# Attention outputs turned in 32x32 blocks on VectorE, output weights loaded in that row order, identity products for the query stacks

## What was changed

The outputs are turned by VectorE in 32x32 blocks straight out of PSUM (OC, PV2), divided, and turned back in blocks (TA); the units TO, TA and TO2 of TensorE go. All OC, TA and PV2 are now on VectorE (before, ScalarE had six OC and three TA). The blocks leave the features in another row order, so Wo1 and Wo2 are loaded in that order, as four transfers in place of two. QM and QM2 no longer select the query halves again, 4 and 16 products of 128 columns, but bring the stacked queries in by one product with the identity, of 256 and 512 columns. The warming ahead of one TA goes. At the end the epsilon of the RMS norm is squared along with the row, so GpSimd does one operation less for each tile; the last product is halved between VectorE and ScalarE; the bias of LS goes first. The three plans are written anew with the units that are left: TO and TA of VectorE stand about where they stood, OC, which took turns with the exponentials, now takes turns with the maxima of the scores. The core of it:

```diff
             for t, n in ((wo1, "Wo1"), (wo2, "Wo2")):
-                eng.dma_start(t[:, :, :], chunks(a[n])).then_inc(w_in["wo"], 16)
+                for c in range(NC):
+                    eng.dma_start(t[:, c, :], a[n][P * c:P * c + P, :].rearrange("(g m) n -> m g n", g=2)).then_inc(w_in["wo"], 16)
...
-        WARM = {("tops", 0): 3, ("TA", 1, 0, 0): 2, ("O", 1, 0): 2, ("T2", 1): 2, ("T3", 1): 2, ("LT", 1): 2, ("LV", 1): 1}
+        WARM = {("tops", 0): 3, ("O", 1, 0): 2, ("T2", 1): 2, ("T3", 1): 2, ("LT", 1): 2, ("LV", 1): 1}
...
+            alone(eng.memset(y_eps[:, :, D:D + 1], RMS_EPS ** 0.5 * D ** 0.5))
...
                 eng.wait_ge(l_sq, i + 1)
-                root(ss1[:, i:i + 1], rms[:, i:i + 1], ms[:, i:i + 1], 1.0 / D, RMS_EPS)
+                alone(eng.tensor_tensor(rms[:, i:i + 1], ms[:, i:i + 1], minus_half[:, 0:1], ALU.pow))
+                eng.sem_inc(root_ready, 1)
...
-                for q in range(HP):
-                    p = pair_of(G, q)
-                    o, cut = p // HG, slice(P * i, P * i + P)
-                    for half, src in (("h", qhi), ("l", qlo)):
-                        eng.matmul(ps[:, bank(u, q), 0:P], selector(p, "q", half), src[:, o, cut], start=(half == "h"), stop=False)
+                eng.matmul(ps[:, bank(u), 0:HP * P], identh, qst[:, HP * G:HP * G + HP, P * i:P * i + P], start=True, stop=False)
                 eng.wait_ge(m_ready, k + 1)
                 for q in range(HP):
-                    mm_ = eng.matmul(ps[:, bank(u, q), 0:P], m_cols[:, k % 2, q, :], identh, start=False, stop=True)
+                    mm_ = eng.matmul(ps[:, bank(u), P * q:P * q + P], m_cols[:, k % 2, q, :], identh, start=False, stop=(q == HP - 1))
                 return mm_
...
-            def TO(u):
-
-                _, k = u
-                eng.wait_ge(out_copied, k + 1)
-                return eng.transpose(ps[:, bank(u), 0:P], outT[:, k % 2, :], ident)
-
-            def TA(u):
-                _, i, n, c = u
-                eng.wait_ge((att_done, att2_done)[n], (GROUPS, NC)[n] * i + (GROUPS // NC, 1)[n] * (c + 1))
-                return eng.transpose(ps[:, bank(u), 0:P], att[:, n, i, P * c:P * c + P], ident)
-
             def O(u):
                 _, i, n = u
-                eng.wait_ge(w_in["wo"], 32)
+                eng.wait_ge(w_in["wo"], 32 * NC)
                 for c in range(NC):
-                    emptied(eng, ("TA", i, n, c))
+                    eng.wait_ge(attT_done[n], NC * i + c + 1)
                     mm_ = eng.matmul(ps[:, bank(u), 0:D], attT[:, n, i, c, :], (wo1, wo2)[n][:, c, :], start=(c == 0), stop=(c == NC - 1))
...
-            def q2_stack(u, with_max):
+            def Q2S(u):
                 _, i, o = u
-                for pair in range(HG // 2):
-                    for j in (2 * pair, 2 * pair + 1):
-                        for half, src in (("h", q2hi), ("l", q2lo)):
-                            mm_ = eng.matmul(ps[:, bank(u, j % 2), P * pair:P * pair + P], selector(HG * o + j, "q", half), src[:, i, o, :],
-                                             start=(half == "h"), stop=(half == "l" and not with_max))
-                    if with_max:
-                        eng.wait_ge(m2_ready, NC * i + o + 1)
-                        for j in (2 * pair, 2 * pair + 1):
-                            mm_ = eng.matmul(ps[:, bank(u, j % 2), P * pair:P * pair + P], m2_cols[:, i, HG * o + j, :], identh, start=False, stop=True)
-                return mm_
-
-            def Q2S(u):
-                emptied(eng, ("Q2P", u[1]))
-                return q2_stack(u, False)
+                emptied(eng, ("Q2P", i))
+                for j in range(HG):
+                    mm_ = product(ps[:, bank(u), P * j:P * j + P], halves(HG * o + j, "q", q2hi[:, i, o, :], q2lo[:, i, o, :]))
+                return mm_
...
             def QM2(u):
-                return q2_stack(u, True)
+                _, i, o = u
+                eng.matmul(ps[:, bank(u), :], identh, q2st[:, i, HG * o:HG * o + HG, :], start=True, stop=False)
+                eng.wait_ge(m2_ready, NC * i + o + 1)
+                for j in range(HG):
+                    mm_ = eng.matmul(ps[:, bank(u), P * j:P * j + P], m2_cols[:, i, HG * o + j, :], identh, start=False, stop=(j == HG - 1))
...
-            def TO2(u):
-                _, i, o = u
-                emptied(eng, ("PV2", i, o))
-                for g in range(2):
-                    mm_ = eng.transpose(ps[:, bank(u), P * g:P * g + P], out2T[:, i, 2 * o + g, :], ident)
...
             def LS(u):
                 _, i = u
+                out = ps[:, bank(u), 0:CTX]
+                emptied(eng, ("L1G",))
+                eng.matmul(out, ones[0:1, :], g1[0:1, NC, :], start=True, stop=False)
                 eng.wait_ge(x3_ready[i], 1)
-                emptied(eng, ("L1G",))
-                return product(ps[:, bank(u), 0:CTX], [(x3T[:, i, c, :], g1[:, c, :]) for c in range(NC)] + [(ones[0:1, :], g1[0:1, NC, :])])
+                for c in range(NC):
+                    mm_ = eng.matmul(out, x3T[:, i, c, :], g1[:, c, :], start=False, stop=(c == NC - 1))
+                return mm_
...
-            def OC(u):
-                _, k = u
-                eng.wait_ge(pv_full, 2 * k + 2)
-                if k >= 2:
-                    eng.wait_ge(att_done, k - 1)
-                eng.activation(outT[:, k % 2, :], ps[:, PV, P * (k % 2):P * (k % 2) + P], ACT.Copy).then_inc(out_copied, 1)
...
+                else:
+                    eng.wait_ge(w_done, 1)
+                    eng.wait_ge(root_ready, LAST_ROOT + 1)
+                    eng.activation(y[:, i, LAST_CUT:D], yw[:, i, LAST_CUT:D], ACT.Copy, scale=rms[:, i:i + 1]).then_inc(l_last[i], 1)
...
+                eng.activation(sq[:, i, :], y_eps[:, i, :], ACT.Square, scale=D ** -0.5, accum_out=ms[:, i:i + 1]).then_inc(l_sq, 1)
...
 
-            def divided(u, out, v, r, done):
-
-                filled(eng, u)
-                link(eng.reciprocal(r, v[:, :, DH]))
-                eng.tensor_tensor(out, v[:, :, 0:DH], r.unsqueeze(2).to_broadcast([P, out.shape[1], DH]), ALU.mult).then_inc(done, 1)
+            def divided(out, v, r, done):
+
+                link(eng.reciprocal(r, v[..., DH]))
+                eng.tensor_tensor(out, v[..., 0:DH], r.unsqueeze(len(r.shape)).to_broadcast(list(out.shape)), ALU.mult).then_inc(done, 1)
 
             def TO(u):
                 _, k = u
                 i, G = divmod(k, GROUPS)
-                out = att[:, 0, i, HG * DH * G:HG * DH * G + HG * DH].rearrange("p (h d) -> p h d", h=HG)
-                divided(u, out, ps[:, bank(u), 0:P].rearrange("p (h d) -> p h d", h=HG), rec[:, k % 2, :], att_done)
-                eng.wait_ge(att_done, k + 1)
-                eng.sem_inc(slot_of(u), 1)
+                eng.wait_ge(out_copied, k + 1)
+                of = slice(P * (G // 2), P * (G // 2) + P)
+                out = att[:, 0, i, of].rearrange("p (b d g) -> p b d g", b=HG, g=2)[:, :, :, G % 2]
+                divided(out, outT[:, k % 2, :].rearrange("p (b d) -> p b d", b=HG), rec[:, k % 2, :], att_done)
 
             def TA(u):
                 _, i, n, c = u
-                filled(eng, u)
-                eng.tensor_copy(attT[:, n, i, c, :], ps[:, bank(u), 0:P]).then_inc(slot_of(u), 1)
+                eng.wait_ge((att_done, att2_done)[n], (GROUPS, NC)[n] * i + (GROUPS // NC, 1)[n] * (c + 1))
+                eng.transpose(attT[:, n, i, c, :], att[:, n, i, P * c:P * c + P]).then_inc(attT_done[n], 1)
 
             def VP(u):
                 filled(eng, u)
...
-                eng.tensor_copy(outT[:, k % 2, :], ps[:, PV, P * (k % 2):P * (k % 2) + P]).then_inc(out_copied, 1)
+                eng.transpose(outT[:, k % 2, :], ps[:, PV, P * (k % 2):P * (k % 2) + P]).then_inc(out_copied, 1)
...
-                eng.tensor_copy(out2T[:, i, 2 * o:2 * o + 2, :], ps[:, bank(u), 0:2 * P].rearrange("p (g n) -> p g n", g=2)).then_inc(slot_of(u), 1)
+                eng.transpose(out2T[:, i, 2 * o:2 * o + 2, :].rearrange("p g n -> p (g n)"), ps[:, bank(u), 0:2 * P]).then_inc(oT2_done, 1)
+                eng.wait_ge(oT2_done, NC * i + o + 1)
+                eng.sem_inc(slot_of(u), 1)
...
             def TO2(u):
                 _, i, o = u
-                heads = slice(H // 2 * o, H // 2 * o + H // 2)
-                out = att[:, 1, i, P * o:P * o + P].rearrange("p (h d) -> p h d", h=H // 2)
-                divided(u, out, ps[:, bank(u), 0:2 * P].rearrange("p (h d) -> p h d", h=H // 2), rec2[:, i, heads], att2_done)
-                eng.wait_ge(att2_done, NC * i + o + 1)
-                eng.sem_inc(slot_of(u), 1)
+                eng.wait_ge(oT2_done, NC * i + o + 1)
+                of = slice(2 * HG * o, 2 * HG * o + 2 * HG)
+                out = att[:, 1, i, P * o:P * o + P].rearrange("p (b d g) -> p g b d", b=HG, g=2)
+                divided(out, out2T[:, i, 2 * o:2 * o + 2, :].rearrange("p g (b d) -> p g b d", b=HG),
...
```

(141 more changed lines are left out.)

1 line of the change is left out of this document (removed).

## The computation

```
def sdpa(q, k, v):
    scores = jnp.einsum('bid,bjd->bij', q, k) * SCALE
    probs = jax.nn.softmax(scores, axis=2)
    return jnp.einsum('bij,bjd->bid', probs, v)
...
x = attention(ln32(x, ln1_s, ln1_b), ln32(x, ln1_s, ln1_b), Wq1, Wkv1, Wo1, bo1) + x
x = attention(ln32(x, ln2_s, ln2_b), context, Wq2, Wkv2, Wo2, bo2) + x
x = geglu_ff(ln32(x, ln3_s, ln3_b), Wff1, bff1, Wff2, bff2) + x
...
out = jnp.einsum('bsh,oh->bso', attn_out, Wfc) + bfc
return rms_norm(out + q, norm_w)
```

## Where the time went without the edit

| | before |
|---|---|
| median of three runs | 155.8 us (155.11 to 157.5) |
| profiled execution, slowest core's time | 155.26 us |
| its span | 153.5 us |
| TensorE busy | 134.6 us (88%) |
| VectorE busy | 90.3 us (59%) |
| ScalarE busy | 86.8 us (57%) |
| GpSimd busy | 30.6 us (20%) |
| share of TensorE in the chain of waits | 66% |

### Profiler output for the unedited kernel

One profiled execution on the slowest core, in us unless ns is written; L12 is line 12 of the kernel. 1 busy time (PEld: TensorE's weight loads), 2 busy tenths in 40 slices (PEclk: granted clock), 3 DMA queues, 4 the chain that ended last, 5 costly groups with the idle time before them and its releaser, 6 DMA issues.

```text
span 153.5 us, 3981 instructions; the slowest of 8 cores (150.4 to 153.5 us)
## 1 busy us (share of the span) xinstructions
PE 134.6 (88%) x1578; PEld 92.3 (60%) x1578; DVE 90.3 (59%) x187; ACT 86.8 (57%) x161; POOL 30.6 (20%) x74
## 2 busy tenths in 40 slices
PE   6988999989975968989989899989888999999870
PEld 2444665455642535446656577759677877999730
DVE  4584648985895774897686773464456256222421
ACT  4446751485765668877784768705516902392460
POOL 7431353348050100110130100022300003000211
PEclk9999999999999599999999999999999999999998
DMA  4788330189999970000000000000000000000001
GB/s 141 156 198 235 100 98 15 35 164 223 189 262 352 292 230 15 0 4 4 0 0 4 4 0 4 0 4 0 0 0 6 2 0 4 0 0 4 0 32 37
DMA packets 8498, 10.81 MB, mean 70 GB/s; under 512 B 1184, under 2 KB 7712, under 8 KB 8224
## 3 DMA queue, kind: packets, MB, share of 16 engines
q1 hardware_dynamic: 7936, 9.94, 24.8%
q0 software_dynamic: 256, 0.52, 1.3%
q10 hardware_dynamic: 288, 0.08, 0.2%
HBM read 8.71 MB, written 0.26 MB: 58 GB/s over the span
## 4 chain that ended last, share of the span: by engine, by line
PE 66%; DVE 11%; ACT 7%; issue 6%; DMA 4%; POOL 3%; SPq 1%; DVEq 0%; POOLq 0%; ACTq 0%
PE ps L487 28%; PE ps L649 9%; DVE mm L1156 5%; PE ps L629 4%; PE ps L774 4%; PE ps L598 4%; DMA wq<-in_Wq 4%; PE ps L671 2%; ACT probs L940 2%; PE ps L693 2%; PE ps L659 1%; PE ps L810 1%; PE ps L609 1%; POOL kst L390 1%; PE ps L664 1%
## 5 line engine op out<-in xcount | busy, mean ns | idle before, releaser
L940 ACT ACTIVATE probs<-ps,unfit 128x512 f32<-128x512 f32 x64 | 40.4, 687 | 9.6 <-PE ps L629 9.4
L1156 DVE TENSOR_REDUCE mm<-ps 128x2 f32<-128x1024 f32 x32 | 38.4, 1219 | 9.3 <-PE ps L598 8.7
L649 PE MATMUL ps<-probs,v 128*32 128x128 f32 x512 | 21.5, 287 | 3.3 <-issue 1.9
L649 PEld LDWEIGHTS ps<-probs,v 128*32 128x32 f32 x512 | 12.6, 111 | 8.6 <-issue 5.0
L487 PE MATMUL ps<-tok,wff 128*128 128x128 f32 x128 | 15.8, 278 | 0.0
L487 PEld LDWEIGHTS ps<-tok,wff 128*128 128x128 f32 x128 | 14.9, 192 | 0.3
L629 PE MATMUL ps<-qm,kst 64*128 64x128 f16 x256 | 13.0, 222 | 1.2 <-ACT probs L940 1.1
L810 PE MATMUL ps<-ones_b 128*128 128x512 bf16 x42 | 12.4, 438 | 1.2 <-POOL ones_b L387 1.2
L598 PE MATMUL ps<-kst,qst 64*128 64x512 f16 x64 | 11.9, 390 | 1.4 <-DVE mm L1156 0.6
L992 ACT ACTIVATE kst<-ps,cols 128x128 f32<-128x128 f32 x16 | 5.0, 363 | 13.6 <-PE ps L487 13.6
L629 PEld LDWEIGHTS ps<-qm,kst 64*128 64x128 f16 x256 | 7.7, 96 | 7.7 <-issue 4.0
(11 more groups left out here) (186 smaller groups left out, 227.9 us busy)
## 6 DMA issues: line engine op xcount, KB each, us to landing
wff<-in_Wff SPq DMA_DIRECT2D x1, 2048.0 KB, 15.0
x<-in_x SPq DMA_DIRECT2D x4, 256.0 KB, 3.5
wkv<-in_Wkv SPq DMA_DIRECT2D x4, 256.0 KB, 5.5
kst<-khi SPq DMA_DIRECT2D x16, 64.0 KB, 2.7
wff<-in_Wff SPq DMA_DIRECT2D x1, 1024.0 KB, 16.6
rows<-in_rows SPq DMA_DIRECT2D x1, 640.0 KB, 8.8
wq<-in_Wq SPq DMA_DIRECT2D x2, 256.0 KB, 5.5
kst<-klo POOLq DMA_DIRECT2D x8, 64.0 KB, 2.9
```

What stands on the lines that cost most here:

```text
L649: mm_ = eng.matmul(ps[VPAD * h:VPAD * h + VPAD, PV, P * (k % 2):P * (k % 2) + P], v1[:, key, HG * G + h, :], probs[:, half, h, P * kc:P * ...
L940: eng.activation(probs[:, half, 2 * q + t, :], ps[:, ST_BANKS[n % len(ST_BANKS)], :], ACT.Exp, scale=unfit[:, 0:1]).then_inc(exp_done, 1)
L1156: eng.tensor_reduce(mm[:, k % 2, blk, q, :], ps[:, bank(u):bank(u) + 2, :], AX.X, ALU.max).then_inc(slot_of(u), 1)
```

## On the chip

New time over old: 0.966, so faster.

| | before | after |
|---|---|---|
| median time | 155.46 us (4 runs) | 149.75 us (4 runs) |
| profiled execution, slowest core's time | 155.26 us | 149.79 us |
| its span | 153.5 us | 148.0 us |
| median span of the eight cores | 152.5 us | 144.7 us |

The ratio is 0.966 (95% interval 0.957 to 0.976). On another chip the same two kernels gave 0.973 (0.961 to 0.985). Ratios compare fast executions alone, but the trace of the kernel before is of a slow one, whose median core took 152.5 us against 149.9 in eleven fast executions on the other chip, so a gain read from that trace can be too large by up to 2.6 us. Between the two traces the median core gained 7.7 us; on the other chip it gained 5.0 (149.9 to 144.9).

A forecast was written before the change was run, and what follows sets the result against it. TensorE was taken to bound the kernel, with VectorE and ScalarE close behind in the steps. 155.8 - 4.7 (TensorE work) - 0.9 (chain before the output product) - 0.5 (end) = 149.7 us, range 146.3 to 153.7.

The forecast's parts named there:

- What is taken from TensorE: Steps and tail: three sets of eight turns, 6.8 us, plus selecting products, about 1.4 and 1.2 us, together 9.4 us.
- How much of it comes back: Full return late in the kernel, partial return in the eight steps; half of 9.4 us counted, 4.7 us.
- VectorE's load: Six output copies and three turn copies move to VectorE, near 2.6 us more; it stays below TensorE.
- The chain before the output product: Between steps and tail, 1.5 us from the turn's copy to the output product; about 0.9 us should go.
- The end: At the kernel's end, the shorter finish adds perhaps 0.5 us of gain.
- The way to the other side: In the steps, eight VectorE waits of about 0.6 us and block turns at twice a copy: about 157 us.

## Looking back

### Why the prediction was right in its time, and where its steps were off

**The main cause.** The change takes work from TensorE, which bounds the eight steps of self-attention and the tail behind them, and most of it comes back as time. On cores without the stall of the last section the steps went from 64.1 to 60.0 us and the tail from 38.7 to 37.7. With 24 turns that nobody waits for put back on TensorE, the steps took 62.5 us and the tail 38.5, and the kernel 0.992 of the time before, against 0.973 for the change on the same chip. With the selecting products put back, steps and tail took 60.7 and 37.8 us. So of the 5.1 us that steps and tail gained, 3.3 are TensorE's time for the turns and 0.7 that for the selecting products; 1.0 was not taken apart, and the round trips of the turns can have a part in it. Beside this the passage from self-attention to the feed-forward gave 1.4 us and the end 0.4.

**The time: right.** 149.7 us were predicted, 149.75 measured, 0.966 of before. But the sum agrees so closely by luck: its terms were off in ways that cancel, it had nothing for the stretch ahead of the first exponential, which became 0.7 us longer, and on another chip the same change gave 0.973.

**What is taken from TensorE: little more than half of what was said.** The prediction read 6.8 us for 24 turns and 2.6 us net for the selecting products, 9.4 us. Put back in two separate runs they raised TensorE's busy time in steps, passage and tail by 4.05 and 1.50 us, 5.55. (It had fallen by 7.1 us there in all; the other 1.6, the two warming products among them, were not taken apart.) The busy time of a group counts each product to its end, 0.33 us for a turn, while the next one starts 0.16 or 0.26 us after it. The price of a turn to TensorE was 0.17 us.

**How much of it comes back: most, and not where it was said.** The prediction expected the work back in full late in the kernel and in part in the steps, where VectorE and ScalarE were nearly as busy, and counted half of the 9.4 us. It was the other way round: the steps became 4.04 us shorter for 4.20 us less of TensorE's busy time, the tail 1.04 us for 1.83. In the tail one wait of TensorE for VectorE's gated product of the feed-forward grew from 0.2 to 0.8 us. That an engine is 80% busy says little when it has slack at the moments that matter. So 4.7 us lay near the 5.1 that steps and tail gained because too much work was multiplied by too small a share.

**VectorE's load: smaller than was said.** The prediction added 2.6 us for nine more copies. The turns did cost VectorE 3.0 us more than the copies in their place (6.8 against 3.8 us), yet its busy time rose by only 0.7 us (89.6 to 90.3 on core 0). One copy of a query stack, 0.7 us, went to ScalarE; the rest was not taken apart.

**The chain before the output product: right in kind, small in size.** 0.9 us was said to go, 1.4 us went from the passage (6.6 to 5.1 us, medians). From the output's copy, now its turn, to the end of the output product it takes 1.9 us, not 3.0: two trips through TensorE and two warming products went, and four VectorE instructions run back to back. The other 0.4 us lie ahead of it, as this chain begins 1.8 us after the last exponential, not 2.2. Two idle turns put into this stretch cost 0.1 us, so it was the waits and not TensorE's time for the turns here.

**The end: right.** 0.5 us was said, 0.4 measured.

**Not all of a core's gain reached the metric.** The prediction did not ask which core would be last. In the profiled execution of the kernel after, the slowest core took 3.2 us more than the median core, against 1.0 us before; on the other chip the median core gained 5.0 us and the time, by its ratio, 4.2.

**The way to the other side was real, and the order averts it.** The prediction named VectorE's queue: a turn that waits there holds things up, and the steps give all back. A block turn did not cost twice a copy (0.312 against 0.286 us), but the queue is as dangerous as feared, by another path than the one named. It is not the turn that waits for its product and delays the next maximum; the turn waits behind a maximum of 1.2 us, and TensorE, which may not start the next step's output before it is done, waits for the turn. With the six output turns of the steps placed one maximum later, and nothing else changed, TensorE waited 5.8 us for them, the steps grew by 7.0 us and the kernel was 1.8% slower than before the change (0.4 to 3.3%). With the same operations in the order of the kernel before, the gain shrank to 0.6%. The new order alone is no gain: the old operations in it were 12% slower, with the places for the turns that I chose. So the operations free the time, and the place of the turns in VectorE's order keeps it.

### What to carry to other kernels

Price an instruction on a pipelined engine by when its successor starts, or by adding idle copies of it, not by its duration or the busy time of its group. When work moves to an engine that runs in order, its place in that queue decides: six instructions of 0.31 us, each one place too late, turned a gain of 3% into a loss of 2%. A transposition of which only the blocks need turning can stay on the engine that must read the tile out of PSUM anyway, if the row order can be put into the load of the next weights.
